# Edge layers of a four-layer graph network: the reciprocal roots of the layer norms move from VectorE to GpSimd's power operation

### What does this kernel compute?

```python
def _layernorm(x, axis=-1, eps=1e-05):
    m = jnp.mean(x, axis=axis, keepdims=True)
    v = jnp.var(x, axis=axis, keepdims=True)
    return (x - m) / jnp.sqrt(v + eps)
...
# layer 0 (e0): h = relu(layernorm(x))
edge_input = jnp.concatenate([x[src], edge_attr], axis=-1)
messages = _gelu(edge_input @ mW1 + mb1) @ mW2 + mb2
gates = jax.nn.sigmoid(_gelu(edge_input @ gW1 + gb1) @ gW2 + gb2)
aggregated = jax.ops.segment_sum(messages * gates, dst, num_segments=x.shape[0])
update = _gelu(jnp.concatenate([x, aggregated], axis=-1) @ uW1 + ub1) @ uW2 + ub2
h = x + update
return (h - mu) * jax.lax.rsqrt(var + 1e-05) * ln_g + ln_b
...
# layer 1 (e1): h = relu(layernorm(x))
e = jnp.concatenate([h[src], h[dst]], axis=-1)
e = jax.nn.relu(e @ Wm1 + bm1) @ Wm2 + bm2
m = jax.ops.segment_sum(e * drop_mask, dst, num_segments=n)
h_new = jax.nn.relu(jnp.concatenate([h, m], axis=-1) @ Wu1 + bu1) @ Wu2 + bu2
```

### Which lines change?

The edge layers' `roots` leave VectorE. GpSimd's step i now gathers group i and then runs `powers` on group i - 4: variance plus eps, the negated mean, the power of -0.5, in e1 the mask, and the product, four instructions in e0 and five in e1. The moments and the norms wait for the new counts. `pipelined` now runs a stage with a given last step from its own lag on. The dense phase and the third layer keep the old `roots`.

```diff
--- before.py
+++ after.py
@@ -41,6 +41,8 @@
 SCALE = 0.703952253
 CUBE = (-3 / 8 * SCALE ** 5, 10 / 8 * SCALE ** 3, -15 / 8 * SCALE)
 ROOT = 11
+POWER = 4
+POWER_LAG = 4
 NO_NODE, NO_EDGE = -1, -2
 assert HI * LO >= N and E_PAD >= E
 
@@ -102,13 +104,13 @@
 
 
     most = max(stage[1] for stage in stages)
-    last = max([n + most] + [stage[2] for stage in stages if len(stage) > 2])
+    last = max([n + most] + [stage[1] + stage[2] for stage in stages if len(stage) > 2])
     first = (most + 2 * UNROLL - 1) // UNROLL * UNROLL
     turns = (n - 1 - first) // UNROLL
 
     def step(g):
         for stage, lag, *always in stages:
-            if g.turn is not None or (always and g.c < always[0]) or (not always and 0 <= g.c - lag < n):
+            if g.turn is not None or 0 <= g.c - lag < (always[0] if always else n):
                 stage(g.shift(-lag))
 
     for i in range(first):
@@ -241,6 +243,9 @@
         var = sb("var", [P, 3 * G])
         guess = sb("guess", [P, 3 * G])
         sq = sb("sq", [P, 2, 3 * G])
+        pool_var = sb("pool_var", [P, 3 * G])
+        less = sb("less", [P, 3 * G])
+        power = sb("power", [P, 3 * G])
         res = sb("res", [P, 2, 3 * G])
         root1 = sb("root1", [P, 3 * G])
         rstd = sb("rstd", [P, 3, 3, G])
@@ -705,6 +710,7 @@
 
         @block.gpsimd
         def _(pool):
+            nc.gpsimd.memset(power[:], -0.5)
             nc.gpsimd.memset(ident[:], 0.0).then_inc(consts, 1)
             nc.gpsimd.memset(before[:], 0.0).then_inc(consts, 1)
             pool.wait_ge(consts, 2)
@@ -774,7 +780,33 @@
                     for c in range(G):
                         gather(into[:, g.at(6), c, :], t[:, :], idx[:, half(g), col + c:col + c + 1], done[g.at(6)])
 
-                pipelined(pool, EG, [(edge_gather, 0)])
+                def powers(g):
+                    w = (3 if ph is e0 else 2) * G
+                    b, before = g.at(3), (POWER if ph is e0 else POWER + 1) * g.j
+                    stats = mv[:, b, :, :, :].rearrange("p q c f -> p (q c) f")[:, 0:w, :]
+                    r = rstd[:, b, :, :].rearrange("p q c -> p (q c)")[:, 0:w]
+                    states = [(ph["norm"], g.j - 2), (ph["mx"], g.j + 1)]
+                    if ph is e0:
+                        states += [(ph["norm_y"], g.j - 6), (ph["my"], g.j - 3)]
+                    for count, value in states:
+                        need(pool, count, value if g.turn is not None else min(value, EG))
+                        pool.sem_inc(pool_turn, 1)
+                    need(pool, ph["root"], before)
+                    pool.sem_inc(pool_turn, 1)
+                    nc.gpsimd.tensor_scalar(pool_var[:, 0:w], stats[:, :, 2], 1.0 / D, EPS, ALU.mult, ALU.add)\
+                        .then_inc(ph["root"].sem, 1)
+                    nc.gpsimd.tensor_scalar(less[:, 0:w], stats[:, :, 1], -1.0, None, ALU.mult).then_inc(ph["root"].sem, 1)
+                    need(pool, ph["root"], before + 2)
+                    nc.gpsimd.tensor_tensor(r, pool_var[:, 0:w], power[:, 0:w], ALU.pow).then_inc(ph["root"].sem, 1)
+                    need(pool, ph["root"], before + 3)
+                    if ph is e1:
+                        nc.gpsimd.tensor_tensor(rstd[:, b, 1, :], rstd[:, b, 1, :], is_last[:, bass.ds(g.j * G, G)], ALU.mult)\
+                            .then_inc(ph["root"].sem, 1)
+                        need(pool, ph["root"], before + 4)
+                    nc.gpsimd.tensor_tensor(nmr[:, b, :, :].rearrange("p q c -> p (q c)")[:, 0:w], less[:, 0:w], r, ALU.mult)\
+                        .then_inc(ph["root"].sem, 1)
+
+                pipelined(pool, EG, [(edge_gather, 0), (powers, POWER_LAG, EG + (4 if ph is e0 else 0))])
 
             for k, ph in enumerate(conv):
                 before_ph = e1 if k == 0 else conv[k - 1]
@@ -857,7 +889,7 @@
             def standard(ph, g, y, lag, q):
 
                 b = g.shift(lag).at(3)
-                need(act, ph["root"], ROOT * (g.j + lag + 1))
+                need(act, ph["root"], (ROOT if ph is dn else POWER) * (g.j + lag + 1))
                 need(act, ph["yx"], g.j - 1)
                 for c in range(G):
                     ins = nc.scalar.activation(yg[:, g.at(2), c, :], y[:, c, :], ACT.Identity,
@@ -904,7 +936,7 @@
                     nc.scalar.activation(carry[:], bank[7][0:D, 0:EG], ACT.Copy).then_inc(carried, 1)
 
                 def norms(g):
-                    need(act, ph["root"], (ROOT if first else ROOT + 1) * (g.j + 1))
+                    need(act, ph["root"], (POWER if first else POWER + 1) * (g.j + 1))
                     need(act, ph["tr_s"], g.j - 2)
                     normed(hs[:, g.at(3), :, 0:D], xs[:, g.at(6), :, :], g.at(3), 0).then_inc(ph["norm_s"].sem, 1)
                     if first:
@@ -1421,6 +1453,8 @@
                 def times(g):
                     need(dve, ph["norm_y"], g.j + 1)
                     dve.sem_inc(dve_turn, 1)
+                    if ph is not dn:
+                        need(dve, ph["xr"], g.j)
                     nc.vector.tensor_tensor(yx[:], yg[:, g.at(2), :, :], wide(rows[:, 0, :]), ALU.mult)\
                         .then_inc(ph["yx"].sem, 1)
                 return times
@@ -1521,6 +1555,8 @@
                         need(dve, ph["xs"][g.at(6)], landed(g, 6, G))
                         need(dve, ph["x_in"][g.at(6)], landed(g, 6))
                     dve.sem_inc(dve_turn, 1)
+                    need(dve, ph["root"], (POWER if first else POWER + 1) * (g.j - 2))
+                    dve.sem_inc(dve_turn, 1)
                     pair_stats(xs[:, g.at(6), :, :], mv[:, g.at(3), 0, :, :])
                     pair_stats((xd if first else xn)[:, g.at(6), :, :], mv[:, g.at(3), 1, :, :]).then_inc(ph["mx"].sem, 1)
 
@@ -1558,6 +1594,8 @@
                         .then_inc(ph["y"].sem, 1)
 
                 def moments_y(g):
+                    need(dve, ph["root"], POWER * (g.j + 2))
+                    dve.sem_inc(dve_turn, 1)
                     need(dve, ph["y"], g.j + 1)
                     dve.sem_inc(dve_turn, 1)
                     pair_stats(y[:, g.at(2), :, :], mv[:, g.shift(4).at(3), 2, :, :]).then_inc(ph["my"].sem, 1)
@@ -1590,26 +1628,19 @@
                     nc.vector.tensor_tensor(oo[:, g.at(3), :, :], xs[:, g.at(6), :, :], tok(bank[4]), ALU.add)\
                         .then_inc(ph["fin_h"].sem, 1)
 
-                def edge_state(g):
-                    if first:
-                        return upto(g, EG, (ph["norm"], g.j - 2), (ph["norm_y"], g.j - 6), (ph["mx"], g.j + 1),
-                                    (ph["my"], g.j - 3))
-                    return upto(g, EG, (ph["norm"], g.j - 2), (ph["mx"], g.j + 1))
-
                 if not first:
                     for s in range(3):
                         need(dve, e0["x_out"][s], ended(EG, 3, s))
                     nc.vector.memset(aggT[:, 2, GE - 1:GE], 0.0).then_inc(idx_step, 1)
                     dve.wait_ge(idx_step, 2)
                     end_pass()
-                of_round = roots_of(ph, edge_state, not first, 3 if first else 2)
                 if first:
                     sums = sums_of(ph, lambda g: msgT[:, g.at(2), :], ph["msg"], D, ph["z"])
                     stages = [(new_y, 4), (edge_moments, 0), (moments_y, 4), (times_g(ph), 5), (times_gate, 2), (new_x, 5),
-                              (sums, 2), (with_b, 0), (of_round, 0, EG + 4)]
+                              (sums, 2), (with_b, 0)]
                 else:
                     sums = sums_of(ph, lambda g: msgT[:, g.at(2), :], ph["msg"], D, ph["z"])
-                    stages = [(spread, 2), (times_drop, 3), (home_x, 2), (new_x, 5), (edge_moments, 0), (of_round, 0), (sums, 3)]
+                    stages = [(spread, 2), (times_drop, 3), (home_x, 2), (new_x, 5), (edge_moments, 0), (sums, 3)]
                 pipelined(dve, EG, stages)
                 need(dve, ph["z"], EG)
                 need(dve, ph["norm"], EG)
```

### Where does the old version spend its time?

The page is one execution under the profiler, slowest core; times in us unless marked ns, Lnnn a source line. Parts: engine busy times, 40 slices in busy tenths (PEclk is TensorE's granted clock), DMA queues, the critical chain, the costliest instruction groups (busy, mean ns, idle before and its releaser), DMA issues. The chain is left out here.

```text
span 6077.1 us, 114688 instructions
## 1 busy us (share of the span) xinstructions
PE 4556.9 (75%) x21763; PEld 2878.8 (47%) x21763; DVE 4309.0 (71%) x14291; ACT 3404.1 (56%) x8530; POOL 3422.6 (56%) x3543
## 2 busy tenths in 40 slices
PE   5777888888799999799999788878878884222222
PEld 2224555555444444455555566656656663222221
DVE  6887888888788888788887688878876663222222
ACT  4665666666699999566666455545545551111110
POOL 0005666666654443444443666466657776777777
PEclk9998999999999999899999788778879885555555
DMA  0002333333333443455555577656657773222222
GB/s 18 0 0 76 105 102 105 102 103 101 101 95 93 94 94 85 111 146 145 144 146 138 157 190 194 171 157 160 163 147 182 185 183 84 61 65 66 66 65 57
DMA packets 1144861, 677.31 MB, mean 111 GB/s; under 512 B 898422, under 2 KB 1096834, under 8 KB 1144745
## 3 DMA queue, kind: packets, MB, share of 16 engines
q1 hardware_dynamic: 1031784, 527.07, 31.8%
q0 software_dynamic: 112960, 148.99, 11.6%
HBM read 445.59 MB, written 232.61 MB: 112 GB/s over the span
## 5 line engine op out<-in xcount | busy, mean ns | idle before, releaser
L724 POOL DMA_INDIRECT xs<-t,idx x1176 | 1126.6, 958 | 912.1 <-DMA idx<-at 532.0
L1197 PE MATMUL bank<-ident,msg 128*96 128x128 f32 (+1 forms) x1568 | 304.9, 328 | 862.1 <-ACT msg L995 778.2
L724 POOL DMA_INDIRECT xs<-c,idx x784 | 761.6, 971 | 294.3 <-issue 233.2
L995 ACT ACTIVATE msg<-xs,now 128x96 f32<-128x96 f32 x784 | 229.2, 364 | 1069.0 <-DMA xs<-c,idx 718.6
L1044 PE MATMUL bank<-cols,before 128*128 128x384 f32 x1756 | 730.7, 518 | 17.3 <-DVE wu_out L1336 14.1
L1197 PEld LDWEIGHTS bank<-ident,msg 128*96 128x96 f32 (+1 forms) x1568 | 217.1, 162 | 1024.7 <-ACT msg L995 663.0
L1208 PE MATMUL bank<-w,aggT 96*128 96x96 f32 (+1 forms) x3136 | 551.4, 335 | 107.7 <-DVE aggT L1497 107.4
L1672 DVE SCALAR_TENSOR_TENSOR y<-bank,now,rows 128x96 f32<-128x96 f32 x392 | 97.2, 310 | 716.3 <-PE bank L1208 716.3
L724 POOL DMA_INDIRECT xd<-in_x_dram,idx x392 | 374.5, 955 | 397.9 <-DVE xn L1567 233.1
L1208 PEld LDWEIGHTS bank<-w,aggT 96*128 96x128 f32 (+1 forms) x3136 | 518.5, 250 | 132.4 <-issue 88.6
L724 POOL DMA_INDIRECT got<-info_d,idx x392 | 388.9, 992 | 242.1 <-DMA found<-got 136.5
(11 more groups left out here) (235 smaller groups left out, 11021.6 us busy)
## 6 DMA issues: line engine op xcount, KB each, us to landing
t<-xn SPq DMA_DIRECT2D x294, 192.0 KB, 2.3
xd<-t SPq DMA_DIRECT2D x294, 192.0 KB, 3.5
goes<-goes_d SPq DMA_DIRECT2D x392, 128.0 KB
xd<-in_x_dram SPq DMA_DIRECT2D x196, 192.0 KB
t<-xo SPq DMA_DIRECT2D x196, 192.0 KB
hd<-t SPq DMA_DIRECT2D x196, 192.0 KB
hs<-t SPq DMA_DIRECT2D x196, 192.0 KB
c<-xn SPq DMA_DIRECT2D x196, 192.0 KB
```

What stands on the lines that cost most here:

```text
L724: nc.gpsimd.indirect_dma_start(out=into, out_offset=None, in_=table, in_offset=bass.IndirectOffsetOnAxis(ap=indices, axis=0)).then_inc(don ...
L1197: ins = nc.tensor.transpose(bank[g.at(2)][0:m, c * P:(c + 1) * P], msg[:, g.at(2), c, 0:m], ident[:])
```

### How long did it take before?

| | |
|---|---|
| time, median of 3 runs | 6074.17 us (6067.67 to 6082.43) |
| the profiled execution: span | 6077.1 us |
| PE, DVE, ACT, POOL busy over the span | 75%, 71%, 56%, 56% |
| e0, 1800 to 2400 us: scans of L1497, one for each group | 75, so 8.0 us for a group |
| e1, 2500 to 3000 us: scans of L1497, one for each group | 57, so 8.77 us for a group |
| gathers in e0 (L724, `xd`), 1800 to 2400 us | mean 943 ns, four for each group |
| gathers in e1 (L724, `xs`), 2500 to 3000 us | mean 994 ns, four for each group, 0.30 us between two |

### Did it help?

Change in run time: +11.0%.

The changed kernel takes 6741.59 us (median of four runs; 6731.88 to 6746.51) against 6071.72 us before (four runs), a ratio of 1.110 with a 95% interval of 1.109 to 1.111: 670 us slower. The profiled execution took 6744.4 us. VectorE's busy time fell from 4309 to 3931 us, and GpSimd's rose from 3423 to 4119 us.

The account below looks back on a forecast made before the run. It took ScalarE to bound e0 and TensorE e1; 0 to 10 us of gain in e0 and about +345 us in e1 from some 32 three-group rounds led to 6420 us, range 6300 to 6560.

Parts of the forecast that it names:

- VectorE's saving is slack: Both edge layers: VectorE binds neither, so removing some 2.5 us of its instructions per group of 8.0 or 8.77 us gains little.
- A loop through the indices in e1: e1: scale and shift wait behind index-delayed gathers, TensorE stops 13.3 us; three groups take 37 us, not 26.3; about +345 us.
- the clock: e1: TensorE's stops may lower its granted clock, which would add to the loss; no size given.
- GpSimd has room in e0: e0: 5 us of gathers and about 2 us of powers fit in 8.0 us per group; gain 0 to 10 us.

### Why the prediction had the direction and half the size

The forecast was 6420 us: some 345 us of loss in e1 and nothing lost in e0. Measured were 6741.6 us, 670 more than before, with a loss in both layers.

The main cause of the 670 us is in two parts, each shown by a run. In e1, about 460 us: the scale and shift of a group stand in GpSimd's queue behind the gathers of the fourth group after it, and for every third group those gathers wait for their indices. With the powers two groups behind the gathers instead of four, and nothing else changed, the kernel took 6309.8 us instead of 6741.6. In e0, 204 us: GpSimd's own work for a group, 10.2 us, is more than the 8.0 us at which ScalarE ran the layer. With e0's roots back on VectorE as well, the kernel took 6105.3 us; the kernel before the change took 6069.7 us in the runs beside it.

**VectorE's saving is slack: right.** ScalarE was busy 96% of e0 and TensorE 96% of e1 before. Some 2.5 us of small VectorE instructions left each group, and no run became faster for it. In the changed e0, VectorE spends 237 of 600 us waiting for TensorE's products of `u`.

**A loop through the indices in e1: right, sized at 37 us for three groups where it is 40.4.** The argument ran: the scan of one step releases the load of indices, then come four gathers, the powers, two passes of norms and the transposes, and TensorE's next products lead to the scan that releases the next load. The trace has this chain link by link:

| link of a round of three groups in e1 | forecast | trace |
|---|---|---|
| end of the scan to the load of indices | 3.9 | 3.5 |
| load of indices to the first gather | 3.4 | 3.5 |
| four gathers | 5.0 | 4.9 |
| powers, to the end of `nmr` | 2.0 | 3.0 |
| norms, to the transposes of `hd` | 3.1 | 3.1 |
| from there to the end of the next such scan | 19.8 | 22.5 |
| sum, us | 37.2 | 40.4 |

Two terms were small. The powers take 3.0 us, not the estimated 2. And after the stop TensorE runs its first products at the lower of its clocks, granted 0.50: the three pairs of products from 3214.72 to 3219.81 took 5.1 us, where the same three took 2.6 us in the kernel before:

```profile
2811.32 1.02 PE L1158 MATMUL bank<-hdT,wu 96*96 96x512 f32 x2
...
2813.89 1.02 PE L1131 MATMUL bank<-hdT,wm 96*96 96x512 f32 x2
```

These 2.5 us are most of the 2.7 us in the last link. The prediction named the clock as an addition, but put no number on it. The whole round is 3.2 us longer than forecast, some 100 us in 32 rounds, which is most of the difference between the forecast 345 us and the 464 us of e1.

**GpSimd has room in e0: wrong, and this is the step that failed.** The prediction set 5 us of gathers and 2 us of powers against 8.0 us for a group and booked 0 to 10 us of gain; no row of the kernel before had the power operation to take its cost from. The 5 us are what four gathers with their gaps took before the change. The trace after it has 10.2 us, and the 3.2 us more are three terms. The four small instructions with their gaps take 3.3 us, as the power of 12 numbers for each partition alone takes 2.31. The gathers with the gaps between them take 6.1, as a gather grew from 0.94 to 1.27 us. And before the first gather behind the powers there is a gap of 0.8 us on the mean, for which the forecast had nothing. With the power replaced by a product of 0.21 us, at the same place with the same waits, e0 went back to 8.0 us for a group, so the power's duration is enough to decide on which side of ScalarE's pace GpSimd falls. The longer gathers stay in that kernel, at 1.28 us.

**Why the gathers grew.** Before, GpSimd waited in e0 until VectorE had made `xn`, the instruction behind the scan, and no gather met a scan (the kernel before, 1800 to 2400 us):

```profile
L724 POOL DMA_INDIRECT xd<-in_x_dram,idx x297 | 280.1, 943 | 315.7 <-DVE xn L1567 204.8 <-issue 72.4 <-ACT hd L825 38.2
```

With GpSimd never idle they meet in every group. From the timeline of the changed kernel in e0:

```profile
2106.81 0.54 DVE L1458 TENSOR_TENSOR yx<-yg,rows 128x384 f32<-128x384 f32 x1
...
2107.09 1.08 POOL L730 DMA_INDIRECT xd<-in_x_dram,idx  x1 [0.31 <-issue]
...
2108.33 1.28 DVE L1531 TENSOR_TENSOR_SCAN aggT<-goes,aggT,msgT 96x512 f32<-96x512 f16 x1
2108.47 1.89 POOL L730 DMA_INDIRECT xd<-in_x_dram,idx  x1 [0.30 <-issue]
...
2118.28 1.27 DVE L1531 TENSOR_TENSOR_SCAN aggT<-goes,aggT,msgT 96x512 f32<-96x512 f16 x1
...
2118.38 1.93 POOL L730 DMA_INDIRECT xd<-in_x_dram,idx  x1 [0.30 <-issue]
```

The two long gathers end 0.75 and 0.76 us after the scan that was running when they began, as if the work had started only then. All 45 gathers that began inside such a scan from 1800 to 2400 us ended 0.75 to 0.77 us after it. The one begun during the product `yx` ends 0.82 us after that product, and so did the other gathers begun in it, 37 in all, within 0.01 us. In that stretch the 236 gathers take 78 us more than at 0.94 us each: 64 us fall on one gather in each group, which meets the scan or the VectorE work just ahead of it, 8 us on the first gather behind the powers, which takes 1.08 us, and 6 us on gathers begun during `yx`.

The Trainium skill, SBUF — State Buffer, section "Who interferes with whom", says that a VectorE instruction with two inputs in SBUF contends with a GpSimd instruction that reads SBUF, and the page's summary of rules that the second one to issue is blocked until the first is done. The trace agrees: `goes` and `msgT` of the scan, `yg` and `rows` of the product all lie in SBUF. The same section infers that a `tensor_tensor` does not stall the making of a transfer's descriptors on GpSimd; here the measurement decides, and the gathers were held, by the scan and by the product `yx`. The other scan of e1, whose one input is a bank of PSUM, does not do this: in the kernel with e0's roots back on VectorE and e1's powers two groups behind, the gather at 3010.13 began inside such a scan (3009.38 to 3010.66) and took the usual 0.94 us. This was read from traces, not isolated by a run of its own.

### What carries over to other kernels?

Before small work goes to an engine that "has room", add up that engine's whole step, with the gaps between its instructions and with the waits in front of them, and compare the sum with the pace of the engine that bounds the stage; 47% busy in e0 was not room for four small instructions, one of them a power of 2.3 us. In an in-order queue, work that others need soon must not stand behind work that runs ahead and waits for something late: the lag between the two stages, here one constant, was worth 432 us. And where nothing waits for the engine that is relieved, the best outcome of such a move is no change; here even the best of the variants tried stayed 0.5% slower.

### What did the runs show of the hardware?

- GpSimd's power took 2.31 us on 128 x 12 numbers and 1.68 us on 128 x 8, which is 0.16 us for each number of a partition and 0.4 us besides; a product of the 12 took 0.21 us. The whole chain of eleven VectorE instructions that it replaced took about 2.2 us.
- A gather begun on GpSimd during a scan of VectorE with both inputs in SBUF ended 0.75 to 0.77 us after the scan in 45 of 45 cases in e0, up to 1.93 us long instead of 0.94; a gather begun during a plain product of two SBUF tiles ended 0.81 to 0.83 us after it, in 37 of 37.
- In e0 the first gather behind GpSimd's small instructions took 1.08 us and came 0.8 us after them on the mean; most gaps between gathers were 0.30 us.
- After stops of 5 us in e1 TensorE's pairs of products took 1.91 us instead of 1.02, at a granted clock of 0.50; after an idle of 2.0 us and, some transposes later, one of 0.8 us a pair took 1.91 us too. The mean granted clock of the layer fell from 1.00 to 0.82, and was 1.00 again with the powers two groups behind, where no stops form.
